# A DLRM tower on one core: other one-hot blocks, layer 1 in single chunks, own tiles two blocks at a time

## The diff under test

The one-hot blocks are 0, 1, 3 and 5 instead of 0, 1, 2 and 4, so blocks 2 and 4 are gathered in place of 3 and 5. The own tiles (pairs inside one block) of each even block are made together with those of the next odd one. The list of steps up to unit 11 is written out by hand. Layer 1 takes chunks 1 to 5 one by one, each with sums of its own (20 sums to keep, 16 to add, where there were 12 and 8), from unit 14 on, one half behind each unit and two behind eight of them; more buffers hold the sums. All three pairs of PSUM banks are in turn from the first group on. SyncE's code is not changed.

```diff
@@ -52,7 +52,7 @@
         1250, 12500, 1000, 1250, 12500, 1000]
 
 
-OH_BLOCKS = (0, 1, 2, 4)
+OH_BLOCKS = (0, 1, 3, 5)
 OH_ROWS = (1000, 1000, 1000, 1250)
 OH_P = 125
 OH_CHUNKS = [n // OH_P for n in OH_ROWS]
@@ -66,11 +66,11 @@
 OTHER_FIELDS = [f for f in range(F) if f not in OH_FIELDS]
 
 
-SPLIT_AT = {(0, 1): 1, (1, 2): 2, (2, 6): 3}
+SPLIT_AT = {(0, 0): 1, (1, 6): 2, (2, 0): 3}
 WARM_UP = 11
-ON_ACT = [(0, 2), (0, 4), (0, 7), (1, 0), (1, 3), (1, 6), (2, 0), (2, 3), (2, 5), (2, 7),
-          (3, 1), (3, 3), (3, 5), (3, 7), (3, 9)]
-ACT_MAKES_FIRST, ACT_MAKES_AFTER = 4, {0: 3, 1: 3, 2: 2, 3: 3}
+ON_ACT = [(0, 2), (0, 7), (1, 3), (1, 5), (1, 7), (2, 0), (2, 4), (2, 5),
+          (2, 6), (2, 7), (3, 2), (3, 4), (3, 6), (3, 7), (3, 8)]
+ACT_MAKES_FIRST, ACT_MAKES_AFTER = 4, {0: 3, 1: 2, 2: 2, 3: 2, 4: 2}
 
 
 
@@ -96,8 +96,8 @@
 
 OWN_PAIRS = [[(3, 0), (0, 1), (1, 2), (2, 3)], [(2, 0), (3, 1)]]
 OWN_ZERO = [[], [(2, 2), (3, 3)]]
-OWN_WITH = {4: [], 5: [4, 5], 6: [], 7: [6, 7], 8: [], 9: [8, 9]}
-TURNED = [k for k in range(NK) if len(OWN_WITH.get(k, [])) == 2]
+OWN_WITH = {k: [k - 1, k] if k % 2 else [] for k in range(NK)}
+TURNED = [k for k in range(NK) if OWN_WITH[k]]
 TURNED_PAIRS = [[(1, 0), (2, 1), (3, 2), (0, 3)], [(0, 2), (1, 3)]]
 TURNED_ZERO = [[], [(0, 0), (1, 1)]]
 
@@ -120,7 +120,7 @@
 
     tiles = []
     for k in range(NK):
-        for own in OWN_WITH.get(k, [k]):
+        for own in OWN_WITH[k]:
             tiles += [(own, None, own), (own, None, own)]
         tiles += [(k, s, i) for i in range(k) for s in range(FB)]
     return tiles
@@ -161,75 +161,74 @@
 E_RING, PROD_RING, DVE_RING, ACT_RING = 4, 6, 4, 4
 
 
-XT_AFTER = {3: 3, 4: 5, 5: 6, 6: 10, 7: 10, 8: 14, 9: 14}
-
-HOT_BEFORE = {("transpose", 0): [(0, 8)], ("group", 0): [(1, 2)], ("transpose", 1): [(1, 6)], ("group", 1): [(2, 2)],
-              ("group", 2): [(2, 2)], ("transpose", 2): [(2, 4)], ("group", 7): [(3, 2)], ("group", 9): [(3, 2)],
-              ("group", 10): [(3, 3)], ("group", 12): [(3, 3)]}
-
-
-
-
-
-EARLY = [((1,), (27, 29, 35, 37, 39, 41, 47, 49)),
-         ((2, 3), (51, 53, 57, 59, 63, 65, 65, 65, 67, 69, 69, 71, 73, 73, 75, 75)),
-         ((4, 5), (83, 85, 89, 89, 91, 91, 91, 91, 93, 93, 95, 95, 97, 97, 99, 99))]
-LATE = [(6, 0), (6, 1), (6, 2), (6, 3)]
+
+NU = NG // 2
+assert NG == 2 * NU == 2 * NBURST
+
+
+
+EARLY_STEPS = [("hot", 0, 8), ("transpose", 0), ("hot", 1, 8), ("transpose", 1), ("unit", 0), ("transpose", 2),
+               ("hot", 2, 4), ("unit", 1), ("hot", 2, 2), ("unit", 2), ("burst", 0), ("burst", 1), ("unit", 3),
+               ("hot", 2, 2), ("transpose", 3), ("unit", 4), ("burst", 2), ("unit", 5), ("burst", 3), ("burst", 4),
+               ("unit", 6), ("unit", 7), ("burst", 5), ("burst", 6), ("transpose", 4), ("burst", 7), ("unit", 8),
+               ("hot", 3, 3), ("unit", 9), ("hot", 3, 2), ("burst", 8), ("hot", 3, 2), ("burst", 9), ("unit", 10),
+               ("hot", 3, 2), ("unit", 11), ("hot", 3, 1), ("transpose", 5), ("burst", 10)]
+
+
+
+TRANSPOSE_AT = {17: 6, 23: 7, 31: 8, 39: 9}
+LAYER_1_FROM, LAYER_1_TWICE_AT = 14, (14, 15, 16, 22, 30, 38, 46, 49)
 
 W1_SPLIT = 2
 W1_LOADS = {6: (1, W1_SPLIT), 7: (W1_SPLIT, NC)}
 MLP_AT = 6
 MLP_LOADS = 2 * 16
 
-EARLY_MM = [(M1 * e + m, m, c, half, c == chunks[0] and half == 0, c == chunks[-1] and half == 1)
-            for e, (chunks, _) in enumerate(EARLY) for m in range(M1) for c in chunks for half in range(2)]
+
+
+EARLY_CHUNKS = range(1, NC - 1)
+EARLY_MM = [(M1 * e + m, m, c, half) for e, c in enumerate(EARLY_CHUNKS) for m in range(M1) for half in range(2)]
 
 
 def step_plan():
 
-    units = []
-    g = 0
-    for k in range(NK):
-        own = len(OWN_WITH.get(k, [k]))
-        units += [(k, list(range(g, g + own)))] if own else []
-        units += [(k, [g + own + 2 * i, g + own + 1 + 2 * i]) for i in range(k)]
-        g += own + 2 * k
-    first = {k: min(g[0] for b, g in units if b == k) for k in range(NK)}
-    early_at = [at for chunks, ats in EARLY for at in ats]
-    assert all(len(ats) == 2 * M1 * len(chunks) for chunks, ats in EARLY)
-    steps = [("transpose", 0), ("group", 0), ("transpose", 1), ("group", 1), ("group", 2), ("group", 3), ("transpose", 2)]
-    bursts = 0
+    steps = []
+    hots = [0] * len(OH_BLOCKS)
+    for what, k, *count in EARLY_STEPS:
+        if what == "hot":
+            steps += [("hot", (k, c)) for c in range(hots[k], hots[k] + count[0])]
+            hots[k] += count[0]
+        else:
+            steps += [("group", 2 * k), ("group", 2 * k + 1)] if what == "unit" else [(what, k)]
+    bursts = len([k for what, k in steps if what == "burst"])
+    begin = len([k for what, k in steps if what == "group"]) // 2
     early = 0
-    for k, groups in units[3:]:
-        steps += [("group", g) for g in groups]
-        g = groups[-1]
-        while 2 * bursts + 1 <= g - 3:
+    for u in range(begin, NU):
+        steps += [("group", 2 * u), ("group", 2 * u + 1)]
+        beside = []
+        if u in TRANSPOSE_AT:
+            beside = [("transpose", TRANSPOSE_AT[u])]
+        elif u >= LAYER_1_FROM:
+            beside = [("layer 1", n) for n in range(early, early + 1 + (u in LAYER_1_TWICE_AT))]
+            early += len(beside)
+        if u < NU - 1:
+            steps += beside
+        while bursts <= u - 2:
             steps.append(("burst", bursts))
             bursts += 1
-        transpose_next = g >= first[k] + XT_AFTER.get(k + 1, NG) - 1 and ("transpose", k + 1) not in steps
-
-        while early < len(early_at) and early_at[early] <= g:
-            steps.append(("layer 1", early))
-            early += 1
-        if transpose_next and k + 1 < NK:
-            steps.append(("transpose", k + 1))
+    steps += beside
     assert bursts == NBURST - 2
     steps += [("layer 1 short", 0), ("burst", bursts), ("burst", bursts + 1), ("layer 1 short", 1)]
-    steps += [("layer 1 late", n) for n in range(len(LATE))]
-    with_hot = []
-    chunks = [0] * len(OH_BLOCKS)
-    for step in steps:
-        for j, n in HOT_BEFORE.get(step, []):
-            with_hot += [("hot", (j, c)) for c in range(chunks[j], chunks[j] + n)]
-            chunks[j] += n
-        with_hot.append(step)
+    steps += [("layer 1 late", m) for m in range(M1)]
     for j, k in enumerate(OH_BLOCKS):
 
-        at = with_hot.index(("hot", (j, OH_CHUNKS[j] - 1)))
-        assert at < with_hot.index(("transpose", k)) and (k == 0 or at > with_hot.index(("transpose", k - 1)))
-    assert [k for what, k in with_hot if what == "transpose"] == list(range(NK))
-    assert [j for what, j in with_hot if what == "layer 1"] == list(range(len(EARLY_MM)))
-    return with_hot
+        at = steps.index(("hot", (j, OH_CHUNKS[j] - 1)))
+        assert at < steps.index(("transpose", k)) and (k == 0 or at > steps.index(("transpose", k - 1)))
+    assert [k for what, k in steps if what == "transpose"] == list(range(NK))
+    assert [g for what, g in steps if what == "group"] == list(range(NG))
+    assert [m for what, m in steps if what == "burst"] == list(range(NBURST))
+    assert [n for what, n in steps if what == "layer 1"] == list(range(len(EARLY_MM)))
+    return steps
 
 
 STEPS = step_plan()
@@ -261,12 +260,9 @@
 def t_pairs():
 
 
-    begin = next(g for what, g in STEPS[STEPS.index(("transpose", OH_BLOCKS[2])):] if what == "group")
     pair, before, last_in = [], [], {}
-    ring = [0, 1]
+    ring = [0, 1, 2]
     for g in range(NG):
-        if g == begin:
-            ring.append(2)
         pair.append(ring.pop(0))
         ring.append(pair[-1])
         before.append(last_in.get(pair[-1]))
@@ -277,7 +273,7 @@
 PAIR, PAIR_BEFORE = t_pairs()
 assert sorted(PAIR[-3:]) == [0, 1, 2]
 
-BANK_OF = {OH_BLOCKS[1]: "ps_z", OH_BLOCKS[2]: "ps_t"}
+BANK_OF = {OH_BLOCKS[1]: "ps_z"}
 
 
 def shared_bank_waits():
...
@@ -349,6 +345,12 @@
         zt = late_z[:, 0:NC * B].rearrange("p (c b) -> p c b", c=NC)
 
         h1_more = tbl_oh[:, 0:2 * M1 * B].rearrange("p (m b) -> p m b", m=2 * M1)
+
+
+        kept_in = [h1_more[:, n, :] for n in range(2 * M1)]
+        kept_in += [emb[:, n, :, :].rearrange("p t f -> p (t f)") for n in (2, 3, 0, 1)]
+        kept_in += kept_in[0:M1]
+        assert len(kept_in) == (len(EARLY_CHUNKS) - 1) * M1
         h1_part = late_z[:, NC * B:(NC + M1) * B].rearrange("p (m b) -> p m b", m=M1)
         xt = sb("xt", [P, NK, B])
         hot_dve = sb("hot_dve", [P, DVE_RING, FB, B], BF16)
...
@@ -496,12 +498,12 @@
                         nc.gpsimd.indirect_dma_start(
                             emb[:, n % E_RING, t, u * D:(u + 1) * D], None, tables[field],
                             bass.IndirectOffsetOnAxis(ap=idx[:, at:at + 1], axis=0)).then_inc(gathered[k], 16)
-            for n in range((len(EARLY) - 1) * M1):
+            for n in range(len(kept_in)):
                 m = n % M1
                 pool.wait_ge(h1_kept, M1 + n + 1)
                 if n >= M1:
                     pool.wait_ge(h1_joined, n - M1 + 1)
```

(30 more changed lines are left out.)

## The computation

```
e = stack([tbl_f[ids[:, f]] for f in range(40)], axis=1)      # 512 x 40 x 32, tables of 1000 to 125000 rows
z[b, p] = e[b, i_p] @ W_p @ e[b, j_p]                         # all 780 pairs i < j, W_p is 32 x 32
h = relu(concat([z, dense_ctx], axis=1) @ W_top1 + b_top1)    # 796 -> 512
h = relu(h @ W_top2 + b_top2)                                 # 512 -> 256
y = h @ W_top3                                                # 512 x 1, float32 throughout
```

## Baseline

| what | value |
|---|---|
| median of 3 runs | 183.48 us |
| the profiled execution | 182.78 us, span 181.0 us, granted clock 1.00 |
| TensorE matmul busy | 170.5 us (94%) |
| VectorE busy | 143.8 us (79%) |
| ScalarE busy | 52.4 us (29%) |
| GpSimd busy | 106.0 us (59%) |
| 96 gathers | first issued at 4.6 us, 16th at 25.45, last at 127.4; 2.4 us to landing (median) |
| own group, block 4's and 5's (first ones of unit 12) | begins at 61.33 us |
| last one-hot matmul of block 4 | begins at 47.14 us, takes 0.40 us |
| load of W1's first chunk, 256 KB | 3.9 us from issue to landing |

### Profiler output for the unedited kernel

The page is one execution under the profiler, slowest core; times in us unless marked ns, Lnnn a source line. Parts: engine busy times, 40 slices in busy tenths (PEclk is TensorE's granted clock), DMA queues, the critical chain, the costliest instruction groups (busy, mean ns, idle before and its releaser), DMA issues.

```text
span 181.0 us, 4820 instructions
## 1 busy us (share of the span) xinstructions
PE 170.5 (94%) x2134; PEld 56.1 (31%) x2134; DVE 143.8 (79%) x140; ACT 52.4 (29%) x53; POOL 106.0 (59%) x114
## 2 busy tenths in 40 slices
PE   6788898899999999999699999999999999999994
PEld 6433332233322222322122222332222224232362
DVE  1798989985699999999869999798799986781600
ACT  3799895891100201121011111102110011102511
POOL 2787777777777777777777777777940013022000
DMA  5998223230247960421000001010000000000000
GB/s 155 340 406 307 33 86 77 60 125 11 38 143 166 339 231 16 117 72 15 14 15 15 15 15 18 11 18 13 14 0 4 0 0 4 0 4 2 0 4 0
DMA packets 7789, 13.12 MB, mean 73 GB/s; under 512 B 2164, under 2 KB 4728, under 8 KB 7768
## 3 DMA queue, kind: packets, MB, share of 16 engines
q1 hardware_dynamic: 4552, 10.71, 17.5%
q0 software_dynamic: 3072, 1.58, 5.5%
q10 hardware_dynamic: 144, 0.52, 0.8%
HBM read 12.67 MB, written 0.00 MB: 70 GB/s over the span
## 4 chain that ended last, share of the span: by engine, by line
PE 49%; POOL 35%; issue 11%; DMA 3%; DVE 0%
POOL emb L496 35%; PE ps_z L711 16%; PE ps_t L697 15%; PE ps_x L745 8%; PE ps_t L757 4%; DMA idx<-ids 2%; PE ps_t L731 2%; PE ps_t L689 1%; DMA emb<-tbl,idx 1%; PE ps_t L724 1%; PE ps_x L670 1%; PE ps_z L768 1%; DVE prod L625 0%
## 5 line engine op out<-in xcount | busy, mean ns | idle before, releaser
L611 DVE TENSOR_TENSOR prod<-ps_t,xt 128x1024 f32<-128x1024 f32 x100 | 116.8, 1219 | 18.1 <-PE ps_t L697 15.3
L496 POOL DMA_INDIRECT emb<-tbl,idx x96 | 94.8, 987 | 31.8 <-issue 29.0
L697 PE MATMUL ps_t<-xt,w_sb 32*64 32x512 f32 x720 | 53.2, 613 | 0.0
L711 PE MATMUL ps_z<-prod,ones 128*32 128x512 f32 x400 | 53.1, 604 | 0.0
L519 ACT ACTIVATE hot_act<-ids,neg_ramp 128x2048 fp8e4<-128x2048 int16 x15 | 28.9, 1992 | 0.0
L504 POOL TENSOR_TENSOR late_z<-late_z,tbl_oh 128x512 f32<-128x512 f32 x8 | 10.1, 1286 | 26.9 <-ACT tbl_oh L549 26.8
L745 PE MATMUL ps_x<-late_z,late_w 128*32 128x256 f32 x320 | 22.2, 379 | 0.0
L711 PEld LDWEIGHTS ps_z<-prod,ones 128*32 128x32 f32 x400 | 8.0, 108 | 40.4 <-DVE prod L611 23.5
L697 PEld LDWEIGHTS ps_t<-xt,w_sb 32*64 32x64 f32 x720 | 12.4, 129 | 23.2 <-issue 14.2
L571 DVE TENSOR_SCALAR hot_dve<-ids,ramp 128x2048 bf16<-128x2048 int16 x19 | 13.6, 756 | 3.8 <-DMA ids<-ids_oh 3.8
L745 PEld LDWEIGHTS ps_x<-late_z,late_w 128*32 128x32 f32 x320 | 10.4, 110 | 18.4 <-issue 16.2
(11 more groups left out here) (65 smaller groups left out, 85.0 us busy)
## 6 DMA issues: line engine op xcount, KB each, us to landing
ids<-ids_oh SPq DMA_DIRECT2D x3, 512.0 KB, 8.2
emb<-tbl,idx POOLq DMA_INDIRECT x96, 2.4
late_w<-w SPq DMA_DIRECT2D x1, 1280.0 KB, 9.8
tbl_oh<-small_tables SPq DMA_DIRECT2D x2, 512.0 KB, 7.3
w_sb<-w_pairs SPq DMA_DIRECT2D x1, 704.0 KB, 4.1
tbl_oh<-small_tables SPq DMA_DIRECT2D x1, 640.0 KB
w_sb<-w_pairs SPq DMA_DIRECT2D x1, 640.0 KB
w_sb<-w_pairs SPq DMA_DIRECT2D x1, 576.0 KB, 5.2
```

Of the source, the lines that this page charges most:

```text
L496: nc.gpsimd.indirect_dma_start(emb[:, n % E_RING, t, u * D:(u + 1) * D], None, tables[field], bass.IndirectOffsetOnAxis(ap=idx[:, at:at + ...
L611: nc.vector.tensor_tensor(prod[:, g % PROD_RING, :].rearrange("p (i b) -> p i b", i=2), ps_t[PAIR[g]][:, :].rearrange("p (i b) -> p i b", ...
L697: last = nc.tensor.matmul(o[cols, :], w_sb[s * D:(s + 1) * D, at:at + P // 2], xt[s * D:(s + 1) * D, kk, :], start=True, stop=True)
L711: last = nc.tensor.matmul(ps_z[q * D:(q + 1) * D, :], ones[:, v * D:(v + 1) * D], prod[:, t // 2 % PROD_RING, t % 2 * B:(t % 2 + 1) * B], ...
```

## Timing with the edit

New time over old: 1.0565, so slower.

The changed kernel takes 193.34 us (median of 4 runs, 193.25 to 193.47) against 183.28 us before (182.03 to 183.48): a ratio of 1.0565, 95% interval 1.0516 to 1.0614. It is 10 us slower. Its profiled execution has a span of 191.5 us (181.0 before) and a mean granted clock of 0.964 (1.00 before). 1.00 is TensorE's level of 2.4 GHz, 0.50 the one of 1.2 GHz.

A forecast was written before the change was run, and what follows sets the result against it. TensorE and VectorE together were taken to bound the middle and end. W1's chunk at about 76 us, 25.7 us to unit 24, 66.5 to the tail and 18.0 of tail gave a 186 us span, 188 us with 2 around it; range 184 to 191.

The forecast's parts named there:

- The late load of W1: At unit 14: W1's first chunk lands at about 76 us, TensorE wants it at about 71 and stands still 5 us.
- The even spread of layer 1: From block 4 and 5's first own tiles to the tail: halves behind single units, about 98 us for 101.7, 3.5 us saved.
- TensorE idles until about 28 us for block 2: Before block 2's transpose: its sixteenth gather is issued only at 25.45 us, so TensorE, in order, stands idle until about 28.
- Block 5's one-hots end at about 64 us: Before the late weights' loads: block 4's gathers land near 49.5 us, 13.7 us of TensorE work follows, ending at about 64.
- The 13.7 us of work behind block 4's transpose: TensorE's list behind that transpose: 4 units, 3 bursts more and ten one-hot chunks, 13.7 us.
- the landing of block 4's gathers: At block 4's transpose: its gathers, now looked up, land near 49.5 us.
- Nothing was set down for the clock: From W1's landing to unit 24: 25.7 us counted, with no term for a lower clock.
- Pairing own tiles: Early stretch: own tiles made in pairs save another 2 us of TensorE.

## Looking back

### Why the time came out above the predicted range

The main cause of the slower kernel is the choice of one-hot blocks 0, 1, 3 and 5, with the plan of one-hot chunks and early steps made for it. With the old blocks and their plan put back in the changed kernel it took 179.17 us instead of 193.34. Half of that loss of 14.2 us is one wait and what follows from it. The loads of W2 and W1 may start only when the last one-hot block is done, which now is block 5 at 67.1 us instead of block 4 at 47.5. W1's first chunk is issued 7.9 us behind W2 and lands at 78.9 us, while TensorE wants it at 73.8. TensorE stands still for 5.1 us and then works 2.4 us longer at the lower clock. With that chunk issued first, and nothing else changed but the place of a 4 KB load, the kernel took 186.46 us. The other half, 7.3 us, lies ahead of unit 12, the first work that needs block 5: it begins at 67.86 us in that kernel and at 60.71 with the old blocks. Between 12 and 33 us TensorE is idle for 5.75 us in the one and for 1.4 in the other.

Step by step:

- **The late load of W1, a wait of 5 us at unit 14, where layer 1 begins: right.** It was 7.9 us of issue, 3.8 us to landing and 5.13 us of waiting.
- **The even spread of layer 1 saves 3.5 us: right.** From unit 24, the first work that needs block 7, to the last, short part of layer 1, where the tail begins, 69.96 us became 66.51, the 66.5 that was forecast. With the new layer 1 alone in the kernel before, the time fell from 183.27 to 180.09 us.
- **TensorE idles until about 28 us for block 2: right** (28.25 us).
- **Block 5's one-hots end at about 64 us: too early by 3.0 us.** The 13.7 us of work behind block 4's transpose were exact (53.24 to 66.97 us). Where it began was wrong: the prediction took the landing of block 4's gathers, 49.5 us, as the start, but TensorE came to that transpose only at 52.66 and didn't wait for it. From block 2's transpose at 28.25 us it had 24.4 us of its own steps and short waits ahead of that point, which the prediction didn't add up. It was already late there: between 12 and 33 us it idled 3.5 us more than before. Two runs on top of the kernel with W1's first chunk first (186.46 us) tested that stretch. With its early waits filled by matmuls that nobody reads, the clock read 1.00 throughout, unit 12 began 1.1 us earlier and the kernel took 184.53 us. With the wait for block 2's gather left out, unit 12 began 1.6 us earlier in the fastest execution, the kernel took 185.38 us in the median, and the wait moved to ScalarE, whose copy of the block stands behind two one-hot chunks of 1.9 us. How the rest splits between VectorE's one-hots and ScalarE's order stays open.
- **Nothing was set down for the clock: wrong, 2.4 us.** From W1's landing to unit 24 the sum had 25.7 us and it took 28.1 (78.94 to 107.03); with W1's first chunk first, and no wait, it took 25.71. The kernel before had run at 1.00 throughout, and the sum priced each stretch of standing still by its length alone. Here the 5.1 us of standing still from 73.8 us brought the clock to 0.50 from about 77 to 83.8 us. With 23 matmuls that nobody reads put into that wait, the clock stayed at 1.00 and 2.2 us were gained from unit 12 to the tail. The Trainium skill, page "TensorE: Matmul & The Clock Gate", section "What's actually happening", says that the array's clock is gated down when it has been idle and let up again when it has been busy, with 1.2 and 2.4 GHz as the two levels. The trace agrees on the two levels and on this wait: 0.50 and 1.00 are what its rows show.
- **Pairing own tiles saves 2 us of TensorE early: wrong.** The first pair took 2.12 us and the second 1.96, as two single ones did (about 1.0 each). The weight loads of the second group of a pair begin only when ScalarE's copy of the odd block is done (24.36 us behind a copy that ends at 24.24, and 42.40 behind 42.29). Only the pairs with other work between copy and use took 1.15 us. This term stood outside the sum that gave the time.

The two missed terms, 3.0 and 2.4 us, make 5.4 of the 5.5 us between the forecast span of 186 us and the 191.5 measured.

### What to carry to other kernels

When a change makes an event later, look for every load that waits on that event, and count the whole queue between the wait and the load that is needed first; issuing the needed one first gave back 6.9 of the 10 us here. Price a stretch in which TensorE stands still by its length and by the slower work that can follow it, unless a later wait takes that up. And take a data landing as the start of a sum only after adding up the engine's own steps to that point.

### What the runs showed of the hardware

- One plain load of SyncE occupied its queue for about 0.45 us, and eight 16 KB copies inside the core's memory took 0.7 us each. Thirteen issues in front of a 256 KB load, the eight copies among them, delayed it by 7.9 us, twice the 3.8 us that it needed to land.
- A pause of TensorE of 2.25 us, with 1 us of idle time not long before it, was followed by a fall of its clock in one execution and not in another. In the changed kernel the clock was 0.50 from 15.5 to 18.9 us behind it. In the run with matmuls put into the later wait, whose steps are the same up to there, it stayed at 1.00 behind the same pause, and then was 0.50 from about 27 to 33.7 us, from within the wait for block 2's gather, where the changed kernel had 0.50 from 29.2 to 32.6.
- Whether such a stretch costs time depended on what came next: the first one ran into a gather that was late anyway and cost next to nothing, the second cost 1.1 us.
